# Two jobs of a two-layer graph attention kernel move to other PSUM banks, and its first three turns are dealt anew

## The chip, the cores and the metric

One core of a Trainium2 chip. The metric is the device time of the whole kernel in microseconds (us), the median of a few runs. Granted clocks are in shares of TensorE's 2.4 GHz.

## What is computed

x is 32 graphs of 256 nodes with 256 features, in float32; adj is a boolean 256 x 256 adjacency matrix for each graph. Two attention layers follow each other, both with a residual:

```python
h = relu(layernorm(x))                              # layer 0
h = layernorm(h) * gamma + beta
q, k, v = split(h @ w_qkv.T)                        # 8 heads of 64
p = softmax(where(adj | eye, q @ k.T * 64**-0.5, -1e9))
x = x + (p @ v) @ w_out.T + b_out
h = relu(layernorm(x))                              # layer 1
q, k, v = h @ Wq, h @ Wk, h @ Wv                    # 4 heads of 64
p = softmax(where(adj, q @ k.T * 64**-0.5, lowest))
x = x + (p @ v) @ Wo + bo
```

Projections and scores are formed from high and low parts (fp32r): hi*hi + hi*lo + lo*hi, three matmuls for each product. So each result that feeds such a product is split when it leaves PSUM: ScalarE copies out the high part, then VectorE subtracts it from the result and writes the low part.

## The kernel before

**Turns and steps.** The kernel is software-pipelined over the graphs. Turn n (0 to 34) holds two steps, S = 2n and S = 2n + 1. A step works on three pairs of heads (q = 0, 1, 2), six heads, one PSUM bank each (head_bank[0..5]). In an even step pairs 0 and 1 are layer 1 of graph n - 2, and pair 2 is pair 0 of layer 0 of graph n; in an odd step all three are pairs 1 to 3 of layer 0 of graph n. In turns 0 and 1 the even steps have pair 2 alone.

**One head's way.** TensorE's score (L1093) fills the head's bank; VectorE's take_scores (L706) adds the mask, takes the row extremes (shift) and writes probs; ScalarE's exps (L508) makes the exponentials and their sums; VectorE's invert (L729) makes the inverse; GpSimd's normalize (L366) multiplies; TensorE's turn_probs (L1127) transposes probs into the same head bank; ScalarE's copy_turned (L518) writes probsT; TensorE's attend (L1058) multiplies with the values into head banks 4 and 5; ScalarE's attended_high and VectorE's attended_low split the result.

**Jobs.** Everything else of TensorE is a job: ("qk0", p), queries and keys of pair p of layer 0 (12 matmuls); ("v0", t), values of row tile t; ("out0", 0), the output projection, whose result becomes x_mid; ("turn0", 0) and ("turn1", 0), the transposes of the normalized h0 and h1 (4 transposes, L1234); ("qk1", p), ("v1", 0) and ("out1", 0) of layer 1. turn0 is drained by VectorE alone (L823), v0 and v1 by ScalarE alone, the qk jobs by ScalarE and then VectorE (L555, L806; L557, L810).

**Banks.** The table JOBS (L71) gives each job its step in the turn, its bank b and its graph's offset from the turn. Banks 0 and 1 are two PSUM banks for jobs alone (OWN = 2). Banks 2, 3, 4 are the head banks 0, 1, 2, lent to jobs between a head's copy_turned and its next score (L191 to L198). A job waits until the one before it in its bank is drained (L190), and in a head bank also until ScalarE has copied that head's turned probabilities:

```python
wait_if(pe, job_drained[b], bank_jobs_before(n, j))
if b >= OWN:
    h, S = b - OWN, STEPS * n + JOBS[j][0]
    turned = latest_step(S - 1, h // 2)
    if turned is not None:
        pe.wait_ge(probsT_written, heads_to(turned, h))
```

A score waits until the jobs in its heads' banks are drained (L1088). ORDER (L89) is the order of the jobs by the table with four moves by put (L96 to L99); all counts of the waits come from it. It must agree with the lists written out by hand.

**Lists.** Each engine has its own list, in one program order, which it never leaves: TensorE from L1306 (turn n from L1343: attend, score, out1, v0 0, turn_probs, qk0 1, qk0 2, qk0 3, turn0; then attend, score, out0, v1, turn_probs, turn1, v0 1, qk0 0, qk1 0, qk1 1), ScalarE from L568, VectorE from L877, GpSimd from L422, SyncE (all loads and stores of graphs) from L310. The first turns, 0 and 1, are written out singly, turn 2 as the first of the loop with exceptions. In the loop GpSimd makes the scales of both norms too (scale0, scale1: a few 128 x 2 operations, L374, L384), and VectorE the moments and their application (norm0_*, norm1_*). VectorE's norm0_apply(g) writes h0 of graph g, which turn0 transposes; norm1_apply(g) writes h1, which turn1 transposes. In the first turns GpSimd also makes low parts of the weights (weights_low: WO0, W1 and WO1 for the output projection and layer 1).

Of the kernel before, what the change touches and what calls it, by code (L numbers as in the profile page):

```python
# [20 lines left out]
def graph_attention(nc, x, adj, w0, wo0, w1, wo1, gamma, beta, bias0, bias1, out):  # L21
# [14 lines left out]
    HEADS = 2 * PAIRS  # L36
# [28 lines left out]
    def latest_step(S, q):  # L65
# [4 lines left out]

    JOBS = {  # L71
# [4 lines left out]
    }  # L76
# [14 lines left out]
    def put(job, in_front_of):  # L91
        ORDER.remove(job)
        ORDER.insert(ORDER.index(in_front_of), job)


    put((0, ("v0", 0)), in_front_of=(0, ("qk0", 3)))  # L96
    put((1, ("v0", 1)), in_front_of=(1, ("turn1", 0)))
    put((1, ("qk0", 0)), in_front_of=(1, ("turn1", 0)))
    put((2, ("qk0", 1)), in_front_of=(1, ("turn1", 0)))  # L99

    def bank_jobs_before(n, j):
        return sum(1 for _, other in ORDER[:ORDER.index((n, j))] if bank_of(other) == bank_of(j))
# [21 lines left out]
    with ExitStack() as ctx:  # L124
# [35 lines left out]
        W0_V, WO0_ALL, W1_ALL, WO1_ALL = range(4, 8)  # L160
# [188 lines left out]
        def _(pool):  # L349
# [16 lines left out]
            def normalize(S, h):  # L366
                if not pair_exists(S, h // 2):
                    return
                pool.wait_ge(inverse_written, heads_to(S, h))
                head = probs[:, S % 2, h, :, :]  # L370
                pool.tensor_tensor(head, head, inverse[:, S % 2, h, :].unsqueeze(2).to_broadcast([P, T, N]),  # L371
                                   ALU.mult).then_inc(probs_written, 1)
# [60 lines left out]
            normalize(1, 1)  # L433
            add_bias0(0)
            normalize(1, 2)
            scale0(2)
            normalize(1, 3)
            normalize(1, 4)
            normalize(1, 5)
            pool.wait_ge(h0_written, 3)  # L440
            weights_low(WO0_ALL)
            normalize(2, 4)
            pool.wait_ge(h0T_low, 3)
            weights_low(W1_ALL)

            normalize(2, 5)
            normalize(3, 0)
            normalize(3, 1)
            normalize(3, 2)
            scale1(0)  # L450
            scale0(3)
            pool.wait_ge(h1_written, 1)
            normalize(3, 3)
            normalize(3, 4)
            normalize(3, 5)
            weights_low(WO1_ALL)

            for n in range(2, G):
                S = STEPS * n
# [9 lines left out]
                S = STEPS * n + 1  # L469
# [12 lines left out]
            S = STEPS * G  # L482
# [16 lines left out]
        def _(act):  # L499
# [82 lines left out]
            exps(0, 5)  # L582
            job(0, ("turn0", 0))
            exps(1, 0)
            job(0, ("v0", 1))
            exps(1, 1)
            job(0, ("qk0", 0))
            exps(1, 2)
            job(1, ("qk0", 1))
            copy_turned(0, 4)  # L590
            copy_turned(0, 5)
            exps(1, 3)
            job(1, ("v0", 0))
            attended_high(0, 1)
            exps(1, 4)
            job(1, ("qk0", 2))
            exps(1, 5)
            for h in range(HEADS):
                copy_turned(1, h)
            job(1, ("qk0", 3))  # L600
            exps(2, 4)
            job(1, ("turn0", 0))

            attended_high(1, 0)
            attended_high(1, 1)
            exps(2, 5)
            exps(3, 0)
            exps(3, 1)
            exps(3, 2)
            exps(3, 3)  # L610
            job(1, ("v0", 1))
            exps(3, 4)
            exps(3, 5)
            copy_turned(2, 4)
            copy_turned(2, 5)
            job(1, ("qk0", 0))
            weights_high(WO1_ALL)
            job(2, ("qk0", 1))
            job(1, ("turn1", 0))
            job(2, ("v0", 0))  # L620
            job(1, ("qk1", 0))
            job(1, ("qk1", 1))

            for n in range(2, G):
                S = STEPS * n
                attended_high(S - 2, 0)
                attended_high(S - 2, 1)
                exps(S, 0)
                exps(S, 1)
                exps(S, 2)  # L630
                exps(S, 3)
                if n == 2:
                    job(n, ("qk0", 2))
                else:
                    job(n, ("v0", 0))
                exps(S, 4)
                exps(S, 5)
                for h in range(HEADS):
                    copy_turned(S - 1, h)
                if n > 2:  # L640
                    job(n, ("qk0", 1))
                    job(n, ("qk0", 2))
                job(n, ("qk0", 3))
                S = STEPS * n + 1
                attended_high(S - 2, 0)
                attended_high(S - 2, 1)
                job(n, ("turn0", 0))
                exps(S, 0)
                exps(S, 1)
                exps(S, 2)  # L650
                exps(S, 3)
                exps(S, 4)
                job(n, ("v1", 0))
                exps(S, 5)
                for h in range(HEADS):
                    if h == 4:
                        job(n, ("turn1", 0))
                    copy_turned(S - 1, h)
                job(n, ("v0", 1))
                job(n, ("qk0", 0))  # L660
                job(n, ("qk1", 0))
                job(n, ("qk1", 1))


            S = STEPS * G
# [34 lines left out]
        def _(dve):  # L700
# [197 lines left out]
            invert(0, 5)  # L898
            take_scores(1, (1,))
            h0_low(0)  # L900
            take_scores(1, (2, 3))
            invert(1, 0)
            take_scores(1, (4, 5))
            invert(1, 1)
            job(0, ("qk0", 0))
            invert(1, 2)
            job(1, ("qk0", 1))
            norm0_x_moments(2)
            norm0_x(2)
            norm0_relu(2)  # L910
            invert(1, 3)
            make_mask0(1)
            attended_low(0, 1)
            invert(1, 4)
            job(1, ("qk0", 2))
            norm0_apply(2)
            take_scores(2, (4, 5))
            invert(1, 5)
            job(1, ("turn0", 0))
            job(1, ("qk0", 3))  # L920

            invert(2, 4)
            h0_low(1)
            attended_low(1, 0)
            attended_low(1, 1)
            take_scores(3, (0, 1))
            invert(2, 5)
            take_scores(3, (2, 3))
            invert(3, 0)
            take_scores(3, (4, 5))  # L930
            invert(3, 1)
            make_mask0(2)
            job(1, ("out0", 0))
            norm1_moments(1)
            invert(3, 2)
            norm0_x_moments(3)
            invert(3, 3)
            norm0_x(3)
            norm0_relu(3)
            norm1_apply(0)  # L940
            invert(3, 4)
            invert(3, 5)
            job(1, ("qk0", 0))
            job(2, ("qk0", 1))
            job(1, ("turn1", 0))
            norm0_apply(3)
            make_mask1(0)
            job(1, ("qk1", 0))
            job(1, ("qk1", 1))

            for n in range(2, G):
# [7 lines left out]
                invert(S, 0)  # L959
                invert(S, 1)  # L960
                invert(S, 2)
                if n == 2:
                    job(n, ("qk0", 2))
                norm0_x_moments(n + 2)
                norm0_x(n + 2)
                norm0_relu(n + 2)
# [2 lines left out]
                invert(S, 5)  # L969
                if n > 2:  # L970
                    job(n, ("qk0", 1))
                    job(n, ("qk0", 2))
                job(n, ("qk0", 3))
                job(n, ("turn0", 0))
                S = STEPS * n + 1
# [81 lines left out]
        def _(pe):  # L1057
# [264 lines left out]
            turn_probs(0)  # L1322
            job(1, ("v0", 0))
            attend(0)
            job(1, ("qk0", 2))
            score(2)
            turn_probs(1)
            job(1, ("qk0", 3))
            job(1, ("turn0", 0))

            attend(1)
            score(3)
            job(1, ("out0", 0))
            job(1, ("v0", 1))
            turn_probs(2)
            job(1, ("qk0", 0))
            job(2, ("qk0", 1))
# [5 lines left out]
            for n in range(2, G):  # L1343
                S = STEPS * n
                attend(S - 2)
                score(S)
                job(n, ("out1", 0))
                if n == 2:
                    job(n, ("qk0", 2))
                else:  # L1350
                    job(n, ("v0", 0))
                turn_probs(S - 1)
                if n > 2:
                    job(n, ("qk0", 1))
                    job(n, ("qk0", 2))
                job(n, ("qk0", 3))
                job(n, ("turn0", 0))
                S = STEPS * n + 1
                attend(S - 2)
                score(S)  # L1360
                job(n, ("out0", 0))
                job(n, ("v1", 0))
                turn_probs(S - 1)
                job(n, ("turn1", 0))
                job(n, ("v0", 1))
                job(n, ("qk0", 0))
                job(n, ("qk1", 0))
                job(n, ("qk1", 1))
# [58 lines left out]
```

## Time and profile before

| | |
|---|---|
| median of 3 runs | 1112.64 us (1112.47 to 1113.12) |
| the profiled execution's own time | 1113.45 us |
| its span | 1111.7 us |
| TensorE matmul / weight load busy | 1096.5 us (99%) / 982.6 us (88%) |
| VectorE, ScalarE, GpSimd busy | 880.4 (79%), 829.9 (75%), 559.2 us (50%) |
| DMA | 34.88 MB, mean 31 GB/s |

The span runs from the first to the last instruction of the profiled execution. PE is TensorE's matmuls, PEld its weight loads, DVE VectorE, ACT ScalarE, POOL GpSimd. Matmuls overlap: two that follow each other at once start 0.12 us apart and are each written down as 0.28 us. An idle time is put down to what ended last before it.

### The profile page before, as it was taken

The numbers are of one execution on the slowest core, as the hardware profiler recorded it, in microseconds if no ns is written. First come the engines' busy times: TensorE is split into PE (matmuls) and PEld (weight loads), VectorE is DVE, ScalarE is ACT, GpSimd is POOL, SyncE is SP. The second block draws the span as 40 slices with busy tenths as digits, with TensorE's granted clock in tenths as the row PEclk, the third lists the DMA queues.
The fourth block names the chain that finished last, engine by engine and source line by source line (L and its number), as shares of the span: only waits on it lengthen the run. The fifth ranks groups of instructions, "written<-read, shape, count | busy, mean of one in ns | idle before, by whom it ended". The sixth has DMA issues, their size and how long they took to land.

```text
span 1111.7 us, 28904 instructions
## 1 busy us (share of the span) xinstructions
PE 1096.5 (99%) x9924; PEld 982.6 (88%) x9924; DVE 880.4 (79%) x3078; ACT 829.9 (75%) x2411; POOL 559.2 (50%) x656
## 2 busy tenths in 40 slices
PE   8889999999999999999999999999999999999998
PEld 7779889889899889898898898898998898988987
DVE  7778878878788888788888788787888787886654
ACT  5668778777778777787787787787787777877765
POOL 4754465454465444564544554544654445644533
PEclk9999999999999999999999999999999999999999
DMA  5000111101111101111001111011111011100010
GB/s 178 23 26 15 34 35 32 34 4 34 35 34 32 35 4 35 34 32 34 19 21 35 34 32 35 4 35 34 36 32 34 5 34 35 34 23 26 1 32 19
DMA packets 47774, 34.88 MB, mean 31 GB/s; under 512 B 19472, under 2 KB 46864, under 8 KB 47632
## 3 DMA queue, kind: packets, MB, share of 16 engines
q1 hardware_dynamic: 47344, 33.04, 10.3%
q8 instruction: 82, 1.34, 0.5%
q14 instruction: 60, 0.49, 0.1%
q10 hardware_dynamic: 288, 0.00, 0.0%
HBM read 24.64 MB, written 8.39 MB: 30 GB/s over the span
## 4 chain that ended last, share of the span: by engine, by line
PE 93%; ACT 2%; DVE 2%; issue 1%; POOL 1%; DMA 1%; SPq 0%; POOLq 0%; DVEq 0%; ACTq 0%
PE jobs L1153 36%; PE head L1084 15%; PE head L1145 14%; PE head L1122 13%; PE head L1153 12%; PE head L1234 2%; ACT probs L514 1%; POOL probs L371 1%; DMA adj<-in_adj 1%; DVE probs L723 0%; SPq L308 0%; ACT probsT L523 0%; DVE stats L746 0%; ACT qk_hi L555 0%; DVE qk_lo L806 0%
## 5 line engine op out<-in xcount | busy, mean ns | idle before, releaser
L371 POOL TENSOR_TENSOR probs<-probs,inverse 128x512 f32<-128x512 f32 x384 | 396.1, 1056 | 472.6 <-DVE inverse L734 427.3
L514 ACT ACTIVATE probs<-probs,shift 128x256 f32<-128x256 f32 x768 | 379.7, 496 | 76.7 <-DVE shift L723 76.5
L723 DVE CUSTOM_DVE_ANT_0 probs<-head,mask 128x256 f32<-128x256 f32 x768 | 274.3, 419 | 13.0 <-PE head L1122 12.9
L523 ACT ACTIVATE probsT<-head 128x512 f32<-128x512 f32 x384 | 197.0, 597 | 2.1 <-PE head L1145 2.0
L1145 PE MATMUL head<-identity,probs 128*128 128x128 f32 x1536 | 179.8, 273 | 2.4 <-POOL probs L371 1.8
L1084 PE MATMUL head<-probsT,values 128*64 128x256 f32 x1520 | 178.7, 384 | 0.0
L1145 PEld LDWEIGHTS head<-identity,probs 128*128 128x128 f32 x1536 | 170.4, 141 | 8.3 <-POOL probs L371 2.8
L1084 PEld LDWEIGHTS head<-probsT,values 128*64 128x64 f32 x1520 | 103.5, 137 | 55.8 <-issue 5.8
L530 ACT ACTIVATE attn_hi<-head 128x512 fp32r<-128x512 f32 (+1 forms) x127 | 62.4, 491 | 110.3 <-PE head L1084 110.3
L514 ACT ACTIVATION_READ_ACCUMULATOR probs<-probs,shift 128x1 f32 x768 | 143.9, 187 | 0.0
L1122 PE MATMUL head<-qk_hi 64*128 64x256 f32 x768 | 115.7, 297 | 0.5 <-DVE attn_lo L740 0.2
L740 DVE TENSOR_TENSOR attn_lo<-head,attn_hi 128x512 fp32r<-128x512 f32 (+1 forms) x127 | 68.2, 557 | 59.2 <-ACT attn_hi L530 59.0
L1153 PE MATMUL jobs<-weights_hi,attn_hi 128*128 128x256 f32 x376 | 111.7, 297 | 0.0
L1153 PE MATMUL jobs<-h0T_hi,weights_hi 128*128 128x256 f32 x384 | 110.8, 289 | 0.4 <-DVE qk_lo L806 0.4
L1122 PE MATMUL head<-qk_lo,qk_hi 64*128 64x256 f32 x768 | 108.6, 279 | 0.0
L1122 PE MATMUL head<-qk_hi,qk_lo 64*128 64x256 f32 x768 | 108.4, 278 | 0.0
L1153 PE MATMUL jobs<-h0T_hi,weights_lo 128*128 128x256 f32 x384 | 108.0, 281 | 0.0
L1153 PE MATMUL jobs<-h0T_lo,weights_hi 128*128 128x256 f32 x384 | 107.8, 281 | 0.0
L1153 PE MATMUL jobs<-weights_hi,attn_lo 128*128 128x256 f32 x376 | 105.0, 279 | 0.0
L1153 PE MATMUL jobs<-weights_lo,attn_hi 128*128 128x256 f32 x376 | 104.8, 279 | 0.0
L1122 PEld LDWEIGHTS head<-qk_hi 64*128 64x128 f32 x768 | 73.0, 186 | 25.3 <-issue 25.0
L806 DVE TENSOR_TENSOR qk_lo<-jobs,qk_hi 128x512 fp32r<-128x512 f32 x96 | 63.2, 684 | 31.3 <-ACT qk_hi L555 31.1
(125 smaller groups left out, 2605.0 us busy)
## 6 DMA issues: line engine op xcount, KB each, us to landing
x_in<-in_x SPq DMA_DIRECT2D x32, 256.0 KB, 3.5
x_again<-in_x SPq DMA_DIRECT2D x32, 256.0 KB, 2.8
out_x<-y SPq DMA_DIRECT2D x31, 256.0 KB, 3.2
adj<-in_adj SPq DMA_DIRECT2D x64, 64.0 KB, 2.5
weights<-in_w SPq DMA_DIRECT2D x8, 128.0 KB, 3.3
weights<-in_w SPq DMA_DIRECT2D x1, 768.0 KB, 8.7
weights<-in_w SPq DMA_DIRECT2D x1, 512.0 KB, 6.3
weights<-in_wo SPq DMA_DIRECT2D x1, 512.0 KB, 7.3
```

Of the source, the lines that this page charges most:

```text
L371: pool.tensor_tensor(head, head, inverse[:, S % 2, h, :].unsqueeze(2).to_broadcast([P, T, N]), ALU.mult).then_inc(probs_written, 1)
L514: last = act.activation(head, head, ACT.Exp, bias=shift[:, S % 2, h, t:t + 1], scale=-1.0, accum_out=sums[:, S % 2, h, t:t + 1])
L523: act.activation(probsT[:, h, :, :], head_bank[h][:, :].rearrange("p (t n) -> p t n", t=T), ACT.Copy).then_inc(probsT_written, 1)
L530: act.activation(attention_part(S, part, attn0_hi, attn1_hi), attended_part(part), ACT.Copy).then_inc(attn_high, 1)
L723: last = dve.tensor_tensor_reduce(out=probs[:, k, h, t, :], in0=head_bank[h][:, t * N:(t + 1) * N], in1=mask[:, t, :], scale=-SCALE, scala ...
L740: dve.tensor_tensor(attention_part(S, part, attn0_lo, attn1_lo), attended_part(part), attention_part(S, part, attn0_hi, attn1_hi).bitcast( ...
L806: dve.tensor_tensor(qk0_lo[:, p, :], jobs[b][:, :], qk0_hi[:, p, :].bitcast(F32), ALU.subtract).then_inc(job_drained[b], 1)
L1084: last = pe.matmul(attended[part][HEAD * e:HEAD * (e + 1), q % 2 * N:(q % 2 + 1) * N], v, probsT[:, 2 * q + e, t, :], start=(t == 0), stop ...
L1122: last = pe.matmul(head_bank[2 * q + e][:, t * N:(t + 1) * N], a[rows, t * P:(t + 1) * P], k[rows, N:2 * N], start=(c == 0), stop=(c == 2))
L1145: last = pe.transpose(head_bank[h][:, c * N + t * P:c * N + (t + 1) * P], probs[:, S % 2, h, t, c * P:(c + 1) * P], identity[:, :])
L1153: last = pe.matmul(out_ap, a(c), b(c), start=(c == 0 and m == 0), stop=(c == chunks - 1 and m == 2))
L1234: last = pe.transpose(jobs[b][:, k * N + t * P:k * N + (t + 1) * P], h[:, t, k * P:(k + 1) * P], identity[:, :])
```

## The change

The table gives ("qk0", 2) bank 3 in place of 1 and ("turn0", 0) bank 0 in place of 4, for all turns. The value jobs ("v0", 1) of turns 1 and 2 move to an earlier place, the queries ("qk0", 2) of turn 1 to a later one. In ScalarE's, VectorE's and GpSimd's lists exps, inverts, normalizations, moments, scales, masks and drains of turns 0 to 2 change places. In the loops nothing changes for n > 2 but the banks. The core of the diff, as a unified one (the list of ScalarE and the put lines whole, of the others the parts with other content):

```diff
@@ -70,7 +70,7 @@
-        ("qk0", 1): (0, 0, 0), ("qk0", 2): (0, 1, 0), ("qk0", 3): (0, 2, 0), ("turn0", 0): (0, 4, 1),
+        ("qk0", 1): (0, 0, 0), ("qk0", 2): (0, 3, 0), ("qk0", 3): (0, 2, 0), ("turn0", 0): (0, 0, 1),
@@ -93,10 +93,10 @@
-    put((0, ("v0", 0)), in_front_of=(0, ("qk0", 3)))
-    put((1, ("v0", 1)), in_front_of=(1, ("turn1", 0)))
+    put((1, ("v0", 1)), in_front_of=(1, ("turn0", 0)))
     put((1, ("qk0", 0)), in_front_of=(1, ("turn1", 0)))
     put((2, ("qk0", 1)), in_front_of=(1, ("turn1", 0)))
+    put((2, ("v0", 1)), in_front_of=(2, ("turn0", 0)))
@@ -433,26 +433,26 @@
             normalize(1, 2)
-            scale0(2)
             normalize(1, 3)
             normalize(1, 4)
+            scale0(2)
             normalize(1, 5)
...
             normalize(2, 4)
+
+            normalize(2, 5)
             pool.wait_ge(h0T_low, 3)
             weights_low(W1_ALL)
-
-            normalize(2, 5)
             normalize(3, 0)
             normalize(3, 1)
             normalize(3, 2)
+            normalize(3, 3)
             scale1(0)
-            scale0(3)
             pool.wait_ge(h1_written, 1)
-            normalize(3, 3)
             normalize(3, 4)
             normalize(3, 5)
+            scale0(3)
             weights_low(WO1_ALL)
@@ -582,42 +582,38 @@
             exps(1, 0)
+            exps(1, 1)
             job(0, ("v0", 1))
-            exps(1, 1)
+            exps(1, 2)
             job(0, ("qk0", 0))
-            exps(1, 2)
+            exps(1, 3)
             job(1, ("qk0", 1))
             copy_turned(0, 4)
             copy_turned(0, 5)
-            exps(1, 3)
+            exps(1, 4)
             job(1, ("v0", 0))
             attended_high(0, 1)
-            exps(1, 4)
-            job(1, ("qk0", 2))
             exps(1, 5)
+            job(1, ("v0", 1))
             for h in range(HEADS):
                 copy_turned(1, h)
+            exps(2, 4)
+            job(1, ("qk0", 2))
+            exps(2, 5)
             job(1, ("qk0", 3))
-            exps(2, 4)
             job(1, ("turn0", 0))
             attended_high(1, 0)
             attended_high(1, 1)
-            exps(2, 5)
...
-            job(1, ("v0", 1))
...
+            job(1, ("qk0", 0))
             copy_turned(2, 4)
             copy_turned(2, 5)
-            job(1, ("qk0", 0))
-            weights_high(WO1_ALL)
             job(2, ("qk0", 1))
             job(1, ("turn1", 0))
             job(2, ("v0", 0))
+            weights_high(WO1_ALL)
@@ -630,16 +626,21 @@
                 if n == 2:
-                    job(n, ("qk0", 2))
+                    job(n, ("v0", 1))
+                    for h in range(4):
+                        copy_turned(S - 1, h)
+                    exps(S, 4)
+                    copy_turned(S - 1, 4)
+                    copy_turned(S - 1, 5)
+                    exps(S, 5)
                 else:
...
@@ -898,54 +900,54 @@
...
+            take_scores(2, (4, 5))
+            norm0_apply(2)
             job(1, ("qk0", 2))
...
+            invert(3, 3)
+            norm1_apply(0)
+            job(1, ("qk0", 0))
+            invert(3, 4)
+            invert(3, 5)
+            job(1, ("turn1", 0))
+            job(2, ("qk0", 1))
+            make_mask0(2)
+            make_mask1(0)
             norm0_x_moments(3)
-            invert(3, 3)
             norm0_x(3)
             norm0_relu(3)
-            norm1_apply(0)
-            invert(3, 4)
-            invert(3, 5)
-            job(1, ("qk0", 0))
-            job(2, ("qk0", 1))
-            job(1, ("turn1", 0))
+            job(1, ("qk1", 0))
             norm0_apply(3)
-            make_mask1(0)
-            job(1, ("qk1", 0))
...
@@ -1322,16 +1322,16 @@
             turn_probs(0)
             job(1, ("v0", 0))
             attend(0)
-            job(1, ("qk0", 2))
+            job(1, ("v0", 1))
             score(2)
             turn_probs(1)
+            job(1, ("qk0", 2))
             job(1, ("qk0", 3))
             job(1, ("turn0", 0))
             attend(1)
             score(3)
             job(1, ("out0", 0))
-            job(1, ("v0", 1))
             turn_probs(2)
@@ -1345,14 +1345,11 @@
-                if n == 2:
-                    job(n, ("qk0", 2))
-                else:
-                    job(n, ("v0", 0))
+                job(n, ("v0", 1) if n == 2 else ("v0", 0))
                 turn_probs(S - 1)
                 if n > 2:
                     job(n, ("qk0", 1))
-                    job(n, ("qk0", 2))
+                job(n, ("qk0", 2))
                 job(n, ("qk0", 3))
                 job(n, ("turn0", 0))
@@ -1362,7 +1359,8 @@
                 job(n, ("turn1", 0))
-                job(n, ("v0", 1))
+                if n > 2:
+                    job(n, ("v0", 1))
                 job(n, ("qk0", 0))
```

## Rows read from the trace of the kernel before

**Rows 1.** The page, its first part: busy us (share of the span) and instructions

```profile
PE 1096.5 (99%) x9924; PEld 982.6 (88%) x9924; DVE 880.4 (79%) x3078; ACT 829.9 (75%) x2411; POOL 559.2 (50%) x656
```

**Rows 2.** TensorE's waits from 0 to 100 us: us, times, longest

```profile
PE head L1153 <- ACT probsT L523: 2.4, 1, 2.4
...
PE jobs L1153 <- DVE x_mid L832: 1.7, 1, 1.7
PE head L1145 <- POOL probs L371: 1.2, 1, 1.2
PE jobs L1153 <- DVE qk_lo L806: 1.2, 2, 0.7
...
PE head L1145 <- DVE shift L723: 0.5, 1, 0.5
...
PE head L1122 <- DVE attn_lo L740: 0.2, 1, 0.2
```

**Rows 3.** Stretches: length, busy PE, PEld, DVE, ACT, POOL, clock, DMA

```profile
38.00:44.00 6.00, 5.05 (x30) 4.30 (x32) 1.27 (x3) 2.83 (x8) 3.21 (x2) 0.72 0.00 0
50.00:53.00 3.00, 1.32 (x11) 1.15 (x10) 2.96 (x12) 1.70 (x8) 2.94 (x3) 1.00 0.00 0
73.00:79.00 6.00, 4.98 (x30) 4.35 (x32) 3.82 (x14) 3.88 (x9) 4.69 (x8) 0.72 0.00 0
606.70:640.40 33.70, 33.70 (x311) 30.32 (x309) 27.71 (x97) 25.64 (x76) 17.00 (x20) 1.00 0.11 29
```

**Rows 4.** TensorE in turn 17: start, us, line, operation, [idle before <- releaser]

```profile
578.41 0.36 PE L1153 MATMUL jobs<-h0T_hi,weights_hi 128*128 128x256 f32 x1
...
579.92 0.28 PE L1153 MATMUL jobs<-h0T_hi,weights_hi 128*128 128x256 f32 x1
...
582.77 0.60 PE L1234 MATMUL head<-identity,h 128*128 128x128 f32 x4
```

**Rows 5.** The other engines in turn 17, and the page on copy_turned

```profile
571.76 0.42 DVE L723 CUSTOM_DVE_ANT_0 probs<-head,mask 128x256 f32<-128x256 f32 x1 [0.20 <-PE head L1122]
...
572.57 0.51 ACT L514 ACTIVATE probs<-probs,shift 128x256 f32<-128x256 f32 x1 [1.47 <-DVE shift L723]
...
578.97 2.98 ACT L523 ACTIVATE probsT<-head 128x512 f32<-128x512 f32 x6
...
582.47 0.69 DVE L806 TENSOR_TENSOR qk_lo<-jobs,qk_hi 128x512 fp32r<-128x512 f32 x1 [0.75 <-ACT qk_hi L555]
...
L523 ACT ACTIVATE probsT<-head 128x512 f32<-128x512 f32 x384 | 197.0, 597 | 2.1 <-PE head L1145 2.0
```

**Rows 6.** The same two in turn 30, 1020 to 1021.2 us

```profile
1020.74 0.69 DVE L806 TENSOR_TENSOR qk_lo<-jobs,qk_hi 128x512 fp32r<-128x512 f32 x1 [3.20 <-ACT qk_hi L555]
...
1021.04 0.38 PE L1234 MATMUL head<-identity,h 128*128 128x128 f32 x2
```

**Rows 7.** A release from VectorE to TensorE

```profile
58.50 0.69 DVE L806 TENSOR_TENSOR qk_lo<-jobs,qk_hi 128x512 fp32r<-128x512 f32 x1 [1.28 <-ACT qk_hi L555]
...
59.34 0.47 PE L1153 MATMUL jobs<-weights_hi,h0T_hi 128*128 128x512 f32 x1 [0.75 <-DVE qk_lo L806]
```

**Rows 8.** VectorE and GpSimd in turn 1

```profile
51.96 0.68 DVE L832 TENSOR_TENSOR x_mid<-jobs,residual 128x512 f32<-128x512 f32 x1
...
52.68 0.75 DVE L746 BATCH_NORM_STATS2 stats<-x_mid 128x6 f32<-128x256 f32 x2
...
54.84 0.30 POOL L378 TENSOR_TENSOR eps_term<-moments,eps_tile 128x2 f32<-128x2 f32 x1
55.22 0.69 POOL L381 TENSOR_TENSOR ln_scale<-eps_term,minus_half 128x2 f32<-128x2 f32 x1
...
56.34 0.70 DVE L795 TENSOR_SCALAR h<-x_mid,moments,ln_scale 128x256 f32<-128x256 f32 x2
...
57.56 3.03 POOL L371 TENSOR_TENSOR probs<-probs,inverse 128x512 f32<-128x512 f32 x3
...
60.72 1.59 DVE L780 TENSOR_SCALAR h<-relu_x,moments,ln_scale 128x256 f32<-128x256 f32 x2
```

More of the change, by code:

```diff
@@ L605, in _ @@
             attended_high(1, 1)
-            exps(2, 5)
[L607 to L610, printed above, removed]
-            job(1, ("v0", 1))
-            exps(3, 4)
-            exps(3, 5)
+            for h in range(HEADS):
+                exps(3, h)
+            job(1, ("qk0", 0))
             copy_turned(2, 4)
             copy_turned(2, 5)
-            job(1, ("qk0", 0))
-            weights_high(WO1_ALL)
             job(2, ("qk0", 1))
@@ L632, in _ @@
                 if n == 2:
-                    job(n, ("qk0", 2))
+                    job(n, ("v0", 1))
[5 more added lines that the diff above has]
+                    exps(S, 5)
                 else:
                     job(n, ("v0", 0))
[L636 to L640, printed above, removed]
+                    exps(S, 4)
+                    exps(S, 5)
+                    for h in range(HEADS):
+                        copy_turned(S - 1, h)
                     job(n, ("qk0", 1))
-                    job(n, ("qk0", 2))
+                job(n, ("qk0", 2))
                 job(n, ("qk0", 3))
@@ L900, in _ @@
             h0_low(0)
+            invert(1, 0)
             take_scores(1, (2, 3))
-            invert(1, 0)
+            invert(1, 1)
             take_scores(1, (4, 5))
-            invert(1, 1)
+            invert(1, 2)
             job(0, ("qk0", 0))
-            invert(1, 2)
+            invert(1, 3)
             job(1, ("qk0", 1))
@@ L909, in _ @@
             norm0_x(2)
+            invert(1, 4)
             norm0_relu(2)
-            invert(1, 3)
+            attended_low(0, 1)
+            invert(1, 5)
             make_mask0(1)
-            attended_low(0, 1)
-            invert(1, 4)
+            take_scores(2, (4, 5))
+            norm0_apply(2)
             job(1, ("qk0", 2))
-            norm0_apply(2)
-            take_scores(2, (4, 5))
-            invert(1, 5)
+            invert(2, 4)
+            job(1, ("qk0", 3))
+            invert(2, 5)
             job(1, ("turn0", 0))
-            job(1, ("qk0", 3))
-            invert(2, 4)
             h0_low(1)
@@ L925, in _ @@
             attended_low(1, 1)
-            take_scores(3, (0, 1))
-            invert(2, 5)
-            take_scores(3, (2, 3))
+            take_scores(3, (0, 1, 2))
             invert(3, 0)
-            take_scores(3, (4, 5))
+            take_scores(3, (3, 4))
             invert(3, 1)
-            make_mask0(2)
+            take_scores(3, (5,))
             job(1, ("out0", 0))
@@ L971, in _ @@
                     job(n, ("qk0", 1))
-                    job(n, ("qk0", 2))
+                job(n, ("qk0", 2))
                 job(n, ("qk0", 3))
@@ L1347, in _ @@
                 job(n, ("out1", 0))
-                if n == 2:
-                    job(n, ("qk0", 2))
-                else:
-                    job(n, ("v0", 0))
+                job(n, ("v0", 1) if n == 2 else ("v0", 0))
                 turn_probs(S - 1)
@@ L1354, in _ @@
                     job(n, ("qk0", 1))
-                    job(n, ("qk0", 2))
+                job(n, ("qk0", 2))
                 job(n, ("qk0", 3))
@@ L1364, in _ @@
                 job(n, ("turn1", 0))
-                job(n, ("v0", 1))
+                if n > 2:
+                    job(n, ("v0", 1))
                 job(n, ("qk0", 0))
```

## The prediction

> **What bounds the kernel now.** The first view is the busy time by engine: TensorE works 1096.5 of 1111.7 us [rows 1], so only its 15.2 idle us, and work that it does at its lower clock, can be won. The second is a table by stretches: in the middle TensorE is busy for all 33.70 us of a stretch of that length, at full clock [rows 3], and a turn takes 33.71: turn0's transposes start at 582.77 and, 13 turns on, at 1021.04 [rows 4, 6]. So the turns from 3 on have no slack, and a wait that the change puts there costs its full length in each. The third is the list of TensorE's waits in the first 100 us. It names the rest: 2.4 for ScalarE's copy of the turned probabilities, 1.7 for x_mid, 1.2 in two waits for qk_lo, 1.2 for GpSimd's probs, 0.5 for shift, 0.2 for attn_lo [rows 2], 7.2 together. The stretches show a second loss there: TensorE's clock has two levels, 2.4 and 1.2 GHz, and its mean was 0.72 over the 6 us from 38 and over those from 73 [rows 3]. That is (1 - 0.72) x 6 / 0.5 = 3.4 us at the lower level, a loss of 1.7 us, and the same again. The 1.7 us wait within 50 to 53 us stood in no such fall (1.00) [rows 3]. The start can therefore give at most 7.2 + 3.4 = 10.6 us.
>
> **What the change touches.** It takes out and adds no instruction. It gives ("qk0", 2) bank 3 (the PSUM bank of head 1) instead of the own bank 1, and ("turn0", 0) the own bank 0 instead of bank 4 (head 2). It also deals the first three turns anew. The lists of turns 3 and later keep their order on every engine, and SP's queue keeps its own; but the table of banks holds for all turns, and there the banks' waits change.
>
> **The later turns.** TensorE's order after turn_probs is qk0 1, qk0 2, qk0 3, turn0. Their starts in one such turn: qk0 1 at 578.41, qk0 2 at 579.92, turn0 at 582.77, with no idle between [rows 4]; qk0 3 lies halfway between the last two.
> (a) qk0 2 in head 1's bank must wait until ScalarE has copied head 1. ScalarE begins its six copies at 578.97 and is done after 2.98 us, at 597 ns for one a step of 0.478, so the second is done at 578.97 + 0.48 + 0.59 = 580.04 [rows 5]. From the end of a VectorE instruction to the matmul that waited for it lie 0.15 us: 58.50 + 0.69 = 59.19, then 59.34 [rows 7]. So qk0 2 can begin at 580.19 where it began at 579.92: 0.27 us later.
> (b) turn0 in bank 0 must wait until qk0 1 has been drained from it, by ScalarE's qk_hi and then VectorE's qk_lo. qk_lo begins at 582.47 and takes 0.69 [rows 5], so turn0 can begin at 582.47 + 0.69 + 0.15 = 583.31 where it began at 582.77. That is 0.54 us. Part (a) is within it, since it only makes TensorE arrive later at the same point: 0.27 at qk0 2 and 0.27 at turn0.
> Does the wait stay in the next turn, or do the other engines come earlier once TensorE is late? VectorE's first take_scores of the step began at 571.76 after a wait for TensorE's scores; ScalarE's first exp began at 572.57 after a wait for shift; the next idle of either is the 0.75 that qk_lo waited for ScalarE's qk_hi [rows 5]: ScalarE's copies and qk_hi stand without idle behind the exps. Both chains start at the same scores, TensorE's is the shorter by 0.54, and so the wait comes back in each turn. The last such turn shows the same distance: qk_lo at 1020.74, turn0 at 1021.04 [rows 6], 0.30 apart as at 582.47 and 582.77. turn0 exists beside qk0 1 in turns 3 to 30: 28 x 0.54 = 15.1 us. Turn 31 has (a) alone: 0.3. **Sum of the later turns: +15.4 us.** What is late behind turn0 (attend, the next scores) moves whole with TensorE; nothing there gives anything back, as nothing there waited. At the low end, with 0.4 in place of 0.54 (the release taken as 0 instead of 0.15), it is 11.2; at the high end, 0.65, it is 18.5.
> The Trainium skill (Perfetto Trace Analysis, Optimization Strategy) says that the same gap repeated over a stretch on the engine that should be saturated can mean too few buffers. It speaks against this change: by it the period should grow by one equal gap per turn.
>
> **The first three turns.** I laid out the new lists by hand with the durations of the rows. Gone: the waits for attn_lo, shift and GpSimd's probs (the value job v0 1 now fills turn_probs' approach, and scale0(2) no longer stands ahead of three normalizations), and for x_mid (v0 1 no longer stands right behind out0 in its bank). Most of the 7.2 us goes, and with 0.5 + 1.2 gone the first fall of the clock should go too. What is late next:
> (c) turn1 of turn 1. It now comes right after qk0 0 and qk0 1, some 3.4 us after x_mid begins. Its chain is longer: x_mid 0.68, stats and moments 1.0, then two normalizations on GpSimd at 1.0 each that stand ahead of scale1(0), scale1 1.07 (54.84 to 55.91), norm1_apply 0.70, releases: about 5.8 [rows 8]. The wait: 2.4.
> (d) score(4). norm0_x(3) and its moments now stand behind turn1 on VectorE, ahead of qk1's low parts: stats twice 0.75, and norm0_apply(3) at 1.59 ahead of the last [rows 8], behind a scale0(3) that can't start earlier. By my layout score(4) waits 1.1 and then 1.9: 3.0.
> (e) qk0 2 of turn 2 in head 1's bank waits for the exps and a value copy ahead of that copy: 0.9 where qk0 3 waited 2.4. (f) qk1 0 of turn 2 lacks the value job as cover for turn1's low part: 0.7. (g) 0.5 in small ones.
> Sum of the new waits: 2.4 + 3.0 + 0.9 + 0.7 + 0.5 = 7.5 against 7.2 before. The 3.4 us of clock loss are the rest: all saved it is -3.1, and if (c) and (d) each bring a fall, +0.3. The waits of 2.4 and 1.7 lie on both sides of that [rows 2, 3]; one fall partly covered by the waits behind it is nearest: **-2 us**. For the range I let the start give between +1 (layout too kind) and -8 (most of my new waits wrong).
> For GpSimd, pulling normalizations ahead of scale0 and scale1 costs nothing where TensorE is next to turn those heads; where it isn't, it is (c). The WO1 weight copy moves behind v0 on ScalarE, and its low part is needed only in turn 3: nothing.
>
> **Total.** +15.4 - 2 = +13.4 us. The profiled execution took 1113.45, of which 1111.7 is the span: 1126.85. The median of the runs is 0.8 lower: 1112.64 + 13.4 = 1126.0.
>
> **Rivals.**
> 1. Faster: the drain is covered. If ScalarE's chain (a wait for shift, then exps and copies with no idle) ran 0.54 us or more ahead of what I read, turn0 would meet a drained bank and only the start counts: 1112.64 - 2 = 1110.6. It decides at whether the first qk_lo of a turn ends by 582.77 - 0.15 = 582.62 or at 583.16. For: VectorE idles 0.75 before it, so it isn't VectorE that is full. Against: the row says 583.16, and 28 turns repeat it [rows 5, 6]. Chance 0.04.
> 2. Only the head's bank counts: a cheaper wait, 0.27 for each turn, as though turn0's were hidden. 28 x 0.27 + 0.3 - 2: 1118.5. Against: the same qk_lo. Chance 0.04.
> 3. The start gives all: 15.4 - 10.6 = +4.8: 1117.4. For: each wait there is named and each list was touched. Against: (c) and (d). Chance 0.05.
> 4. The clock falls in the later turns too. Two waits of 0.27 within 3 us in each turn could bring TensorE down to 1.2 GHz after them. At 1.7 us for each fall it is 28 x 1.7 = 48 more: 1174. Against: waits of 0.2 and one of 1.7 with no fall after them [rows 2, 3]; a fall came after 0.5 and 1.2. Chance 0.02. The Trainium skill (TensorE: Matmul & The Clock Gate, A second HAM failure mode) tells of PSUM banks whose cycling leaves many short idles, between which the clock swings; by that rule this rival would hold. The turn in the rows has no idle and no fall, which leaves it untested.
> 5. The change does nothing in the later turns, the table of banks being for the first three only: it is the same as rival 1, and the diff's table has no turn in it. Within its 0.04.
>
> **How the numbers follow.** The forecast has 0.85. Its own range joins the low price of the later turns with the whole clock saved (11.2 - 3.1) and the high one with little won (18.5 - 0.6), further ends seldom falling together: 1120.7 to 1130.5. Rivals 2 and 3 lie just under it; the lower end goes to 1119.5, and what is left out is rivals 1, 2, 3 and 4 in part and the ends of the forecast, less than 0.2. About 0.2% (2.2 us) is what a measurement of this kernel can tell from no change. Faster 0.05 (rival 1 and a start better than -15), same 0.02, slower 0.93.
>
> **What would show it.** Right: a period of about 34.25 instead of 33.71 us in the middle; in each turn TensorE idle of some 0.27 before qk0 2, released by ScalarE's probsT, and 0.27 before turn0, released by VectorE's qk_lo, about 7.6 us each over the run; the clock at 1.00 there. In the start: waits for h1 (L795) of about 2.4 at turn1, for qk_lo near score(4), and attend(4), which follows turn 2's last job, some 2 us earlier. Wrong: a period of 33.71 (rival 1), one of 33.98 (rival 2), 0.50 clock in the middle (rival 4), or attend(4) more than 5 us earlier (rival 3).

## The result and the profile after

The changed kernel takes 1125.76 us (median, 1125.27 to 1126.2), the kernel before 1112.56 in the same comparison. The ratio is 1.0121, with a 95% interval of 1.0109 to 1.0133: 13.2 us slower. The profiled execution took 1126.2 us with a span of 1124.5, that is 12.8 more than the span of before.

The page's first part after the change, for [rows 1]:

```profile
PE 1107.5 (98%) x9924; PEld 983.9 (87%) x9924; DVE 882.5 (78%) x3078; ACT 829.2 (74%) x2411; POOL 557.4 (50%) x656
```

TensorE has 11.0 us more of busy time for the same 9924 matmuls. Part of what it now waits is written down as busy, and the next views show why. First TensorE in turn 17, as in [rows 4], its matmuls and then two of its weight loads; start, us, engine, line, operation:

```profile
582.84 0.36 PE L1153 MATMUL jobs<-h0T_hi,weights_hi 128*128 128x256 f32 x1
...
584.24 0.28 PE L1153 MATMUL jobs<-h0T_hi,weights_lo 128*128 128x256 f32 x1
584.61 0.35 PE L1153 MATMUL head<-h0T_hi,weights_hi 128*128 128x256 f32 x1
584.80 0.28 PE L1153 MATMUL head<-h0T_lo,weights_hi 128*128 128x256 f32 x1
...
587.38 0.28 PE L1153 MATMUL head<-h0T_hi,weights_lo 128*128 128x256 f32 x1
587.74 0.63 PE L1234 MATMUL jobs<-identity,h 128*128 128x128 f32 x4
588.30 2.81 PE L1084 MATMUL head<-probsT,values 128*64 128x256 f32 x24
```

```profile
584.58 0.19 PEld L1153 LDWEIGHTS head<-h0T_hi,weights_hi 128*128 128x128 f32 x1 [0.27 <-issue]
...
587.71 0.42 PEld L1234 LDWEIGHTS jobs<-identity,h 128*128 128x128 f32 x4 [0.25 <-issue]
```

qk0 1 starts at 582.84. Its last matmul starts at 584.24, and the first of qk0 2 at 584.61: 0.37 later instead of 0.12. The second comes 0.19 after that instead of 0.12, which costs 0.07 more. The last matmul of qk0 3 starts at 587.38 and turn0 at 587.74: 0.36 instead of 0.12. From qk0 1 to turn0 it is 4.90 us where [rows 4] have 582.77 - 578.41 = 4.36: 0.54 more. Each matmul is written down as 0.28 long and so reaches 0.16 past the start of the next. A hole of 0.25 between two of them therefore leaves only 0.09 of idle in the record. The weight loads show the two holes whole, 0.27 and 0.25, but name no releaser ("issue"). ScalarE and VectorE in the same turn, for [rows 5]; the first line is the step's first take_scores:

```profile
576.19 0.42 DVE L725 CUSTOM_DVE_ANT_0 probs<-head,mask 128x256 f32<-128x256 f32 x1 [0.20 <-PE head L1122]
```

```profile
583.42 2.97 ACT L523 ACTIVATE probsT<-head 128x512 f32<-128x512 f32 x6
586.28 0.59 ACT L555 ACTIVATE qk_hi<-jobs 128x512 fp32r<-128x512 f32 x1
```

```profile
586.90 0.69 DVE L808 TENSOR_TENSOR qk_lo<-jobs,qk_hi 128x512 fp32r<-128x512 f32 x1 [0.75 <-ACT qk_hi L555]
```

The second copy of the six ends at 583.42 + 0.48 + 0.59 = 584.49 and qk0 2 starts 0.12 later. qk_lo ends at 586.90 + 0.69 = 587.59 and turn0 starts 0.15 later, as in [rows 7]. From the first take_scores to the end of that qk_lo it is 587.59 - 576.19 = 11.40 us, exactly as before the change (583.16 - 571.76). From the same take_scores to turn0 it is 11.55 where it was 11.01: VectorE's and ScalarE's chain keeps its length, and TensorE's is stretched by 0.54 to meet it. turn0 of turn 3 in the kernel before, then of turns 3 and 30 in the changed one:

```profile
110.78 0.60 PE L1234 MATMUL head<-identity,h 128*128 128x128 f32 x4
```

```profile
107.63 0.63 PE L1234 MATMUL jobs<-identity,h 128*128 128x128 f32 x4
```

```profile
1033.44 0.63 PE L1234 MATMUL jobs<-identity,h 128*128 128x128 f32 x4
```

That is (1033.44 - 107.63) / 27 = 34.29 us for a turn; before it was 33.71. From one turn to the next it is 34.28 or 34.29, and 34.41 once. The list of TensorE's waits over the whole span (us in total, times, longest):

```profile
PE head L1234 <- DVE h L797: 2.0, 1, 2.0
PE head L1122 <- DVE qk_lo L812: 1.8, 1, 1.8
...
PE head L1145 <- POOL probs L371: 0.6, 2, 0.3
...
PE head L1122 <- DVE attn_lo L742: 0.3, 1, 0.3
...
PE head L1153 <- ACT probsT L523: 0.2, 1, 0.2
```

The waits of the later turns are not in it by name. In the view by line they stand as "issue", 28 times each: for the jobs (L1153, from 100 to 1050 us) and for turn0's transposes (L1234). These are the idles of the weight loads shown above. The kernel before has no idle for L1153 in that stretch, and no "issue" for L1234.

```profile
  issue: 7.8, 28
  ACT probsT L523: 0.2, 1
```

```profile
  issue: 7.0, 28
```

And the start. The stretches, for [rows 3], with the same columns (TensorE's granted clock is third from the end):

```profile
48.00:54.00 6.00, 4.01 (x36) 3.79 (x34) 2.92 (x13) 4.77 (x16) 3.68 (x5) 1.00 0.00 0
54.00:60.00 6.00, 6.00 (x32) 5.38 (x33) 4.88 (x15) 2.32 (x4) 2.43 (x4) 0.72 0.05 12
60.00:66.00 6.00, 4.16 (x42) 3.33 (x42) 5.31 (x17) 1.93 (x6) 2.12 (x3) 0.86 0.23 59
66.00:72.00 6.00, 6.00 (x46) 5.41 (x43) 5.93 (x26) 6.00 (x22) 2.87 (x3) 0.85 0.00 0
606.70:640.40 33.70, 33.53 (x305) 29.93 (x306) 27.24 (x97) 25.63 (x75) 16.96 (x20) 1.00 0.11 29
```

The clock is 1.00 in the middle, and so it is in each of the four stretches of 200 us from 110 to 910 and from there to 1060. In the start TensorE waits 2.0 for h at turn1 and 1.8 for qk1's low part at score(4), and behind each of the two the clock fell: a loss of (1 - 0.72) x 6 = 1.7 us behind the first and of (0.14 + 0.15) x 6 = 1.7 behind the second. turn0 of turn 3, by which both kernels have done the same work, starts at 107.63, where before it started at 110.78: the start won 3.2 us by there. Turn 3 has its own wait ahead of turn0 in that, so without it the start won 3.7. The account of the spans: 28 x 0.58 - 3.7 + 0.3 in turn 31 = 12.8. The last term fits: behind turn0 of turn 30 the changed kernel has 91.06 us left (1124.5 - 1033.44) and the one before 90.66.

### The profile page after: what moved, and what is told of

Its sections match the earlier page's. It is cut to its first block, busy times and chain, and to the rows that moved or that the text cites. A ratio compares the mean times of both kernels' runs of the same rounds, so it can differ in the third digit from the quotient of the medians.

```text
span 1124.5 us, 28904 instructions
## 1 busy us (share of the span) xinstructions
PE 1107.5 (98%) x9924; PEld 983.9 (87%) x9924; DVE 882.5 (78%) x3078; ACT 829.2 (74%) x2411; POOL 557.4 (50%) x656
## 4 chain that ended last, share of the span: by engine, by line
PE 92%; ACT 3%; DVE 2%; issue 1%; POOL 1%; DMA 0%; POOLq 0%; DVEq 0%; ACTq 0%
PE jobs L1153 31%; PE head L1153 16%; PE head L1084 15%; PE head L1145 14%; PE head L1122 13%; ACT probs L514 2%; PE jobs L1234 2%; PE head L1234 1%; ACT probsT L523 1%; DVE probs L725 1%; POOL probs L371 0%; DVE stats L748 0%; DMA x_in<-in_x 0%; PE head L1241 0%; ACT h1T_hi L559 0%
## 5 line engine op out<-in xcount | busy, mean ns | idle before, releaser
L725 DVE CUSTOM_DVE_ANT_0 probs<-head,mask 128x256 f32<-128x256 f32 x768 | 274.4, 420 | 13.2 <-PE head L1122 13.0
L1153 PE MATMUL jobs<-weights_hi,attn_hi 128*128 128x256 f32 x376 | 111.8, 297 | 0.0
L1153 PE MATMUL jobs<-weights_hi,attn_lo 128*128 128x256 f32 x376 | 105.0, 279 | 0.0
L1153 PE MATMUL jobs<-weights_lo,attn_hi 128*128 128x256 f32 x376 | 104.8, 279 | 0.0
L1153 PEld LDWEIGHTS jobs<-weights_hi,attn_hi 128*128 128x128 f32 x376 | 70.3, 187 | 8.5 <-issue 0.4
L1153 PE MATMUL head<-h0T_hi,weights_hi 128*128 128x256 f32 x256 | 74.1, 289 | 2.8 <-ACT probsT L523 0.2
L557 ACT ACTIVATE qk_hi<-head 128x512 fp32r<-128x512 f32 x62 | 37.1, 599 | 51.0 <-PE head L1153 51.0
L1153 PE MATMUL jobs<-h0T_hi,weights_hi 128*128 128x256 f32 x256 | 74.7, 292 | 0.0
```

The source lines that it names most:

```text
L557: act.activation(qk1_hi[:, p, :], jobs[b][:, :], ACT.Copy).then_inc(high_written, 1)
L725: last = dve.tensor_tensor_reduce(out=probs[:, k, h, t, :], in0=head_bank[h][:, t * N:(t + 1) * N], in1=mask[:, t, :], scale=-SCALE, scala ...
L1153: last = pe.matmul(out_ap, a(c), b(c), start=(c == 0 and m == 0), stop=(c == chunks - 1 and m == 2))
```

## Experiments

In e1, e2, e4 and e5 only the banks of some turns change. Their common edit lets the bank of a job depend on its turn, with the four places that ask for it:

```diff
-    def bank_of(j):
-        return JOBS[j][1]
+    OTHER = {("turn0", 0): 4}
+
+    def bank_of(j, n=LAST_TURN):
+        return OTHER[j] if j in OTHER and n > 2 else JOBS[j][1]
```

**Which of the two banks costs what.** e1 has OTHER as shown, e2 has {("qk0", 2): 1}, both on the changed kernel. e3, also on the changed kernel, has {("qk0", 2): 1, ("turn0", 0): 4}, so that only the new start is left. e4 is the kernel before with {("qk0", 2): 3, ("turn0", 0): 0}, the banks alone.

> The changed kernel with turn0 back in head 2's bank from turn 3 on; qk0 2 keeps head 1's bank. Theory (both jobs wait for the same ScalarE chain, and turn0's wait contains qk0 2's): qk0 2 still starts 0.27 late in each turn, turn0 no later than that; period 34.0 us, time 1117.6, that is 8 below the changed kernel. Rival (it is head 1's bank alone that costs, turn0's wait is only its echo): the period stays 34.29 and the time 1125.8.

> The changed kernel with qk0 2 back in bank 1 from turn 3 on; turn0 keeps bank 0. Theory (the waits are nested): qk0 2 starts on time, turn0 waits the whole 0.54 by itself; period 34.25 to 34.29 us, time 1124.5 to 1125.8, the same as the changed kernel within 0.1%. Rival (the two costs add): the period falls to 34.0 and the time to 1117.

> The changed kernel with both jobs in the old banks from turn 3 on: the new start alone. Theory: period 33.71 as before, all of the start's gain kept, 3.7 below the kernel before by the start of attend(4): 1108.9. Rival (what the start wins is given back behind it, in turns 2 and 3): 1112.6.

> The kernel before with only the two banks changed from turn 3 on: the banks alone. Theory: period 34.29 us in 28 turns, 28 x 0.58 + 0.3 = 16.5 above the kernel before: 1129.1. Rival (the stretched period needs the new lists of the first turns, which leave ScalarE late): the period is 33.71 and the time 1112.6.

| kernel | median us | ratio to before (95%) | period, turns 3 to 30, us |
|---|---|---|---|
| changed | 1125.76 | 1.0121 (1.0109 to 1.0133) | 34.29 |
| e1, turn0 in head 2's bank | 1119.46 | 1.0065 (1.0050 to 1.0080) | 34.05 |
| e2, qk0 2 in bank 1 | 1125.36 | 1.0118 (1.0101 to 1.0134) | 34.29 |
| e3, the new start alone | 1109.44 | 0.9978 (0.9968 to 0.9988) | 33.71 |
| e4, the banks alone | 1128.85 | 1.0148 (1.0133 to 1.0163) | 34.29 |

The period is the distance of turn0 in turns 3 and 30, divided by 27. e2 equals the changed kernel: without the wait at qk0 2, turn0 waits for all of it. So the two waits are nested and don't add. With one wait in place of two the hole sticks out of the matmul's record by more, and the list of waits now names it, in e2:

```profile
PE jobs L1236 <- DVE qk_lo L810: 10.5, 28, 0.5
```

```profile
587.52 0.63 PE L1236 MATMUL jobs<-identity,h 128*128 128x128 f32 x4 [0.38 <-DVE qk_lo L810]
```

It reads 0.38 for a wait of 0.54, since 0.16 of it lies under the record of the matmul ahead; the list's 10.5 us for 28 waits are what sticks out of the record, not what TensorE lost (28 x 0.58 = 16.2). e1 was expected at 34.0 and 1117.6. Its period came as 34.05, and its time is the 28 x 0.34 + 0.3 above e3 that this gives. Head 1's bank alone costs 0.34 in a turn and not 0.27: TensorE restarts 0.25 late, and most of the rest is the 0.07 by which its second matmul is late. e3 keeps the start's gain: 1109.44 where 1108.9 was expected. (The 3.7 us that its expectation puts at attend(4) are those of turn0 of turn 3; attend(4) itself starts at 74.73 in the changed kernel and at 77.60 before, 2.9 earlier, with one value job more ahead of it.) e4 shows the cost without the new lists: 16.8 us above the median of before in that comparison (1112.06), where 16.5 were expected. The difference of the changed kernel and e3 says the same: 16.3.

**What turn0 waits for.** Two ways to take its wait away. e9 is the changed kernel with one move in ScalarE's list; e5 has OTHER = {("turn0", 0): 1}.

```diff
                     exps(S, 5)
-                    for h in range(HEADS):
+                    for h in range(4):
                         copy_turned(S - 1, h)
                     job(n, ("qk0", 1))
+                    copy_turned(S - 1, 4)
+                    copy_turned(S - 1, 5)
```

> The changed kernel with ScalarE's high part of qk0 1 moved, from turn 3 on, from behind its sixth copy of turned probabilities to behind the fourth. Theory (what turn0 waits for is ScalarE's list of exps and copies, then qk_hi, then VectorE): qk_lo comes two copies, 0.96 us, earlier, turn0 finds bank 0 drained, and only the wait of qk0 2 for head 1's copy is left: period 34.05, time 1119.5, as with turn0 back in head 2's bank. Rival (the own bank 0 itself, or VectorE, is what costs): period 34.29, time 1125.8.

> The changed kernel with turn0 in the own bank 1, behind v0 0 in place of qk0 1, from turn 3 on. Theory (the price is the distance to the job ahead in the bank, not the kind of bank): v0 0 was drained some 5 us earlier, so turn0 doesn't wait; period 34.05, time 1119.5. Rival (an own bank costs turn0 in any case): period 34.29, time 1125.8.

e9 took 1118.4 us (0.6% above before, 1.0044 to 1.0074), with a period of 34.06; e5 took 1118.13 (1.0042 to 1.0072), 34.06 too. The periods are as expected; the times lie 1.1 and 1.4 below the 1119.5 expected, which is within what the falls of the clock in the start can shift (see below). So neither bank 0 nor its being an own bank costs. What costs is that the job ahead in the bank has its way out of PSUM at the end of ScalarE's exps and copies. Either an earlier place of that step in ScalarE's list or another job ahead in the bank takes the wait away.

**The start.** e6 and e8 stand on e3. e6 takes the scale of layer 1's norm forward; e8 has that and moves norm0_apply(3); e7 has only the second in its simplest form.

```diff
@@ e6, VectorE, then GpSimd
+            invert(3, 2)
             norm1_moments(1)
-            invert(3, 2)
...
+            scale1(0)
             normalize(3, 3)
-            scale1(0)
@@ e7, VectorE (e8: behind invert(4, 2) in turn 2)
-            norm0_apply(3)
             job(1, ("qk1", 1))
+            norm0_apply(3)
```

> The new start with the old banks from turn 3 on, and in turn 1 invert(3, 2) ahead of norm1_moments on VectorE and scale1(0) ahead of normalize(3, 3) on GpSimd. Theory: turn1's wait of 2.0 us came from two normalizations that stand ahead of scale1(0); it falls to about 0.2, the fall of the clock behind it goes, and the whole gains 1.5 to 3 over the new start with the old banks (1109.4): 1107. Rival (the chain of score(4) sets the end of the stretch): score(4) waits as much longer as turn1 waits less: 1109.4.

> As the kernel with scale1(0) early, and norm0_apply(3) moved from ahead of the last low part of qk1 to behind the inverts of step 4. Theory: score(4) no longer waits for qk1's last low part (1.3 to 1.8 us before), the wait for head 1's copy behind it grows by less than that; 1 to 2 below the kernel with scale1(0) early: 1105.5. Rival (ScalarE's exps and copies set the end of the stretch in any case): no lower than it.

> The new start with the old banks from turn 3 on, and norm0_apply(3) moved from ahead of qk1's last low part to right behind it; scale1(0) stays late. Theory: score(4)'s wait for that low part (1.3 to 1.8 us) goes, but ScalarE's exps, which follow VectorE's take_scores, come only 0.3 earlier and the wait for head 1's copy takes most of it: 1109, within 0.1% of the new start with the old banks. Rival: the whole 1.3 to 1.8 is won: 1107.8.

| kernel | median us | ratio to before (95%) |
|---|---|---|
| e3 | 1109.44 | 0.9978 (0.9968 to 0.9988) |
| e6 | 1108.15 | 0.9966 (0.9953 to 0.9979) |
| e7 | 1108.43 | 0.9969 (0.9959 to 0.9980) |
| e8 | 1105.83 | 0.9946 (0.9929 to 0.9962) |

In the changed kernel GpSimd made the two normalizations and then the scale, right ahead of turn1 (for [rows 8]):

```profile
50.18 2.04 POOL L371 TENSOR_TENSOR probs<-probs,inverse 128x512 f32<-128x512 f32 x2 [1.38 <-DVE inverse L736]
52.17 0.19 POOL L378 TENSOR_TENSOR eps_term<-moments,eps_tile 128x2 f32<-128x2 f32 x1
52.45 0.69 POOL L381 TENSOR_TENSOR ln_scale<-eps_term,minus_half 128x2 f32<-128x2 f32 x1
```

and TensorE waited at turn1 and again at score(4):

```profile
53.96 1.02 PE L1234 MATMUL head<-identity,h 128*128 128x128 f32 x4 [1.99 <-DVE h L797]
...
64.15 0.43 PE L1122 MATMUL head<-qk_hi 64*128 64x256 f32 x2 [1.84 <-DVE qk_lo L812]
```

In e6's profile turn1 waits 0.65 instead of 2.0 and the clock doesn't fall behind it, but score(4) waits 0.9 and 1.9, and the clock falls there. By the medians e6 won 1.3 us, a little less than the 1.5 to 3 expected: the rival, that score(4) takes some back, holds in part. e7 won 1.0 over e3's median, and 0.7 over that of the same kernel in its own comparison (e10 below, 1109.14), where its theory gave 0.4 and the rival 1.3 to 1.8. It lies nearer to the theory, and so do its waits: the 1.3 for qk1's low part is gone, but 0.4 for attn_lo comes in its place, and the wait for head 1's copy grows from 0.6 to 1.0. e8 shortens turn1's wait to 0.7 and takes away the longer one of score(4). Its clock stays at 1.00 throughout, and it beats both kernels, by 5.5 us the one before (its median in that comparison was 1111.35). TensorE's remaining waits there:

```profile
52.63 0.66 PE L1237 MATMUL head<-identity,h 128*128 128x128 f32 x4 [0.68 <-DVE h L799]
...
59.75 0.39 PE L1125 MATMUL head<-qk_hi 64*128 64x256 f32 x2 [0.90 <-DVE qk_lo L814]
...
67.35 0.36 PE L1156 MATMUL head<-h0T_hi,weights_hi 128*128 128x256 f32 x1 [0.98 <-ACT probsT L525]
```

**The clock in the start.** e10 is e3 once more.

> The new start with the old banks from turn 3 on, once more. Theory: the instructions of its first three turns start within 0.1 us of the first look, and the fall of the clock behind score(4), which the changed kernel's profile had and the first look at this one had not, comes in some executions and not in others; then the start of turn 3 lies at 106.3 or at about 107.1. Rival (the fall hangs on the lists and banks): no fall again, 106.3.

It took 1109.14 us (0.9969 to 0.9990 of before). Its profile differs from e3's in one thing. The stretches and the waits at score(4), first of e3, then of e10:

```profile
54.00:60.00 6.00, 5.96 (x30) 5.37 (x31) 5.25 (x15) 2.31 (x4) 2.43 (x4) 0.72 0.05 12
60.00:66.00 6.00, 4.65 (x52) 3.63 (x51) 5.40 (x19) 2.17 (x7) 2.13 (x3) 1.00 0.22 59
66.00:72.00 6.00, 5.38 (x43) 4.90 (x42) 5.90 (x25) 6.00 (x20) 3.28 (x4) 1.00 0.00 0
```

```profile
63.91 0.39 PE L1124 MATMUL head<-qk_hi 64*128 64x256 f32 x2 [1.35 <-DVE qk_lo L814]
```

```profile
54.00:60.00 6.00, 5.97 (x42) 4.84 (x42) 5.25 (x15) 2.92 (x5) 2.44 (x4) 1.00 0.05 12
60.00:66.00 6.00, 3.24 (x34) 2.89 (x34) 5.22 (x17) 1.54 (x6) 2.12 (x3) 0.84 0.21 59
66.00:72.00 6.00, 6.00 (x45) 5.41 (x44) 5.93 (x26) 6.00 (x20) 2.99 (x3) 0.88 0.00 0
```

```profile
61.10 0.39 PE L1124 MATMUL head<-qk_hi 64*128 64x256 f32 x2 [0.90 <-DVE qk_lo L814]
...
63.94 0.52 PE L1124 MATMUL head<-qk_hi 64*128 64x256 f32 x2 [1.86 <-DVE qk_lo L814]
```

After the same wait of 2.0 us at turn1 the clock fell in e3 (0.72 over 6 us) and did not in e10 (1.00). In e10 TensorE came to score(4) earlier and waited 0.9 + 1.9 there for the same VectorE work, so that its second pair starts at the same time in both (63.91 and 63.94); but in e10 the clock fell behind that. turn0 of turn 3 then starts at 106.96 instead of 106.28. The expectation named the two times and the second fall; that the first would be missing it had not. The same instructions at the same times can thus meet a fall or not, and a start of this kernel is known from one profile to 0.7 us only.

How many falls an execution had can be told without a profile of it, from its mean granted clock. One loss of 1.7 us is 0.15% of the span, so 1.000 means no fall, 0.998 one and 0.997 two. The profiles agree: e3's and e10's have 0.998 and one fall each, those of the kernel before and of the changed one 0.997 and two, e8's 1.000 and none. The times of the executions by it, for the kernel before (those of e10's comparison) and for e3 and e10 together:

| mean clock | before: executions, us | e3 and e10: executions, us |
|---|---|---|
| 1.000 | 6: 1110.85 to 1111.21 | 3: 1108.89 to 1108.93 |
| 0.998 | 7: 1111.80 to 1112.09 | 9: 1108.94 to 1109.84 |
| 0.997 | 4: 1112.66 to 1113.31 | 4: 1109.75 to 1110.73 |

Without any fall the new start is worth 2.0 us. In the kernel before a fall costs about 1.0; in the new start the first costs between nothing and 0.9. That fits the two profiles: e3's fall lies ahead of the waits at score(4) and of their slack (1109.03), e10's behind them (1109.66). The 4.4 us between the spans compare two falls before with one in e3, in the slowest of all executions of the kernel before (1113.45). The medians, 2.6 us apart, are the better measure of the gain. In the same way part of e8's 5.5 us is that all four of its executions have 1.000; against the executions of before with 1.000 (1110.82 to 1110.91) it is 5.0.

## Why the prediction was right, and where not

**The later turns: right in mechanism, 1 us too small.** The forecast was 0.54 a turn at turn0, nested, 28 turns and 0.3: +15.4. It was 0.58, or 16.3 to 16.8 in all. The 0.54 stands exactly (4.90 - 4.36). What the sum lacked, and had put at nothing, is the restart: attend comes 0.56 behind turn0 instead of 0.52. (Its low end, 11.2, also left out turn 31's 0.3.) Rival 2's price, 0.27 for the head's bank alone, lacked 0.07 for the same reason (e1). That the wait comes back in each turn is shown by the equal period of the turns in the changed kernel and by e4, which has it without the new lists; that both chains start at the same scores, by the 11.40 us that stay and the 11.01 that become 11.55.

**The start: -2 forecast, -3.7 by the profiles, -2.6 by the medians of e3.** The errors of the two sums lie on opposite sides, so the total came closer (1126.0 against 1125.76) than its terms; that much is luck. The sum had 7.5 us of new waits and one fall, partly covered. The changed kernel's list has 4.4 in that stretch (2.0, 1.8, 0.3, 0.3) and e10's 5.4, and the changed kernel had two falls, as the one before. So the waits were put too high, and the clock, which was to give back part of its 3.4 us, gave back none in that execution. That the executions without any fall differ by 2.0 meets the -2, but not for its reasons. (c), turn1's wait for two normalizations and the scale, was 2.4 and measured 2.0. (d), 1.1 and 1.9 at score(4), was 0.9 and 1.9 in e10; in the changed kernel's own profile the first was covered by the fall behind (c), as the choice of one fall partly covered supposed. But two falls came there, not one. (e) was put at 0.9 and measured 0.6 in e3 and nothing in the changed kernel, where the second fall seems to cover it: e10, with the same fall, has no such wait either. (f) was put at 0.7, and the list of waits has 0.3 for h1T_lo there; of the small ones the wait for attn_lo has 0.3. The list of waits that the working started from left out 1.1 for h at the first transposes and 0.2 for h0T, so its 10.6 was not all there was; the first transposes start at 8.65 before and at 8.70 after, and nothing was won there.

**Rivals.** Rival 1 (the drain is covered) falls with qk_lo's end at 587.59 against turn0's 587.50 at the earliest. Rival 2 falls with the period of 34.29 and with e1, which is its case and has 34.05. Rival 3 (the start gives all) falls with (c) and (d). Rival 4 (the clock falls in the later turns) falls with a granted clock of 1.00 from 110 to 1060 us. The Trainium skill (TensorE: Matmul & The Clock Gate, A second HAM failure mode) tells of a kernel in which short idles from cycling through PSUM banks made the clock swing; here 0.5 us of such idles in each turn did not. Of a gap that repeats on the engine that should be saturated the Trainium skill (Perfetto Trace Analysis, Optimization Strategy) says that too little PSUM or SBUF for the next tile can be behind it. The gap did repeat here, and e5, another bank, took 0.23 of the 0.58 away; but e9 took the same 0.23 away with the banks as they were, by the order of ScalarE's list.

**The sign that came in another form.** The prediction said that two idles of 0.27 would stand in each turn with their releasers, about 7.6 us each over the run. Their sizes came, 7.8 and 7.0 us, but ahead of the weight loads, as "issue" without a releaser, and not in the list of waits.

## What to carry to other kernels

Where a table of buffers is shared by the first turns and the steady loop, price the change in the loop first: 0.58 us times 28 outweighed all that the start won, and the same lists with the old banks in the loop are faster than both. A new buffer for a job is priced by the distance between its start and the end of the job ahead in it, on the engine that drains it. In a kernel at 99% busy measure the period between the same instruction in two turns, and look at the idle ahead of the weight loads: a hole shorter than a matmul's record hardly shows among the matmuls (of the 12.8 us here 11.0 were added to TensorE's busy time). And where falls of the clock differ between executions, compare executions with the same mean clock.

## What was unexpected of the hardware

A wait of TensorE costs a little more than its own length: with a hole of 0.25 us a turn grew by 0.34 (e1), with 0.54 by 0.58 (e2). And the fall of the clock after one and the same wait of 2.0 us came in one execution and not in another (0.72 in e3 and 1.00 in e10 over the same 6 us). What such a fall costs depends on what follows it: the 1.7 us lost by the clock lengthened the kernel before by about 1.0 and the new start by nothing to 0.9.
